# First attention: heads placed on two halves of the operand partitions, one head per score unit

### Which function is being tuned?

```python
x = x + attn_a(layernorm(x))   # 32 query heads, 8 key/value heads, head size 8, rotary, causal
x = x + ffn(layernorm(x))      # silu(gate) * up, inner size 1024
x = x + attn_b(layernorm(x))   # 16 heads of 16, biases, causal
x = x + ffn(layernorm(x))
```

```python
scores = jnp.einsum('bhqd,bhkd->bhqk', q, k) / jnp.sqrt(jnp.float32(8))
scores = jnp.where(causal, scores, -jnp.inf)
out = jnp.einsum('bhqk,bhkd->bhqd', jax.nn.softmax(scores, axis=-1), v)
```

### What was edited?

Each head pair of a group gets its own half of the partitions: heads 0 and 1 on rows 0 to 63, heads 2 and 3 on rows 64 to 127. The keys are held in both halves. The zero rows and the rows of maxima lie at 48 to 63 of each half. The S units, which held up to four heads in one bank, now hold one head each, with one or two query tiles side by side, and consecutive units take heads 0, 2, 1, 3. The two matmuls of a T piece take one head of each half, into two banks. The operand loads become twice as many DMAs, as do the loads of maxima. Units per group go from 38 to 40; the number and widths of the matmuls and of the reductions stay. GpSimd fills KT with one constant and a QT of half the size.

```diff
 MAX_ROW = 96
+HEAD_ROWS = P // 2
+MAX_A = HEAD_ROWS - PARTS
...
-LOADS_A = len(Q_RUNS_A) + len(K_RUNS_A)
+LOADS_A = 2 * (len(Q_RUNS_A) + len(K_RUNS_A))
...
+HEAD_ORDER = (0, 2, 1, 3)
...
-    for i in range(TILES):
-        full = i // 4
-        if full:
-            units += [(i, 0, [h], 0, NT) for h in range(HG)]
-        w = (i % 4 + 1) * P
-        if 2 * w <= NT:
-            n = NT // w if w != 3 * P else 1
-            units += [(i, full, list(range(h, h + n)), full * NT, w) for h in range(0, HG, n)]
-        else:
-            units += [(i, full, [h], full * NT, w) for h in range(HG)]
+    for c in range(CHUNKS):
+        first = c * CHUNK
+        if c:
+            for i in range(first, first + CHUNK):
+                units += [(c, h, [(i, 1, 0, NT, False)]) for h in HEAD_ORDER]
+        for tiles in ((first + 3,), (first, first + 2), (first + 1,)):
+            segments = [(i, 2 * c, c * NT, (i - first + 1) * P, True) for i in tiles]
+            units += [(c, h, segments) for h in HEAD_ORDER]
...
-            QT = att_a_sb("QT", [P, 3, CHUNKS, HG, NT], BF16)
+            QT = att_a_sb("QT", [P, 3, CHUNKS, HG // 2, NT], BF16)
...
+                        for top in range(2):
+                            for part, n, row in Q_RUNS_A:
+                                row += top * HEAD_ROWS
+                                sp.dma_start(QT[row:row + n * DA, g % 3, c, :, :],
+                                             src[part * DA:(part + n) * DA, 2 * top:2 * top + 2, t]).then_inc(done, 16)
+                            for part, n, row in K_RUNS_A:
+
+                                row += top * HEAD_ROWS
+                                sp.dma_start(KT[row:row + n * DA, g, t],
+                                             scratch_a[head + part * DA:head + (part + 1) * DA, t].unsqueeze(0)
+                                             .broadcast_to([n, DA, NT])).then_inc(done, 16)
...
-                sp.wait_ge(s_in.pad, 3)
+                sp.wait_ge(s_in.pad, 2)
...
+            nc.gpsimd.memset(KT[:, :, :].bitcast(F32), ONES_PAIR).then_inc(s_in.pad, 1)
             nc.gpsimd.memset(QT[:, :, :, :, :].bitcast(F32), 0.0).then_inc(s_in.pad, 1)
-            nc.gpsimd.memset(KT[0:MAX_ROW, :, :].bitcast(F32), 0.0).then_inc(s_in.pad, 1)
...
-                    for x0, h in enumerate(heads):
-                        dst = PS[:, bank, x0 * w:(x0 + 1) * w]
-                        last = nc.tensor.matmul(dst, QT[0:MAX_ROW, g % 3, i // CHUNK, h, i % CHUNK * P:(i % CHUNK + 1) * P],
-                                                KT[0:MAX_ROW, g, k0:k0 + w], start=True, stop=True)
+                    top = h // 2 * HEAD_ROWS
+                    rows = slice(top, top + MAX_A)
+                    at = 0
+                    for i, _, k0, w, _ in segments:
+                        q = i % CHUNK * P
+                        last = nc.tensor.matmul(PS[:, bank, at:at + w], QT[rows, g % 3, i // CHUNK, h % 2, q:q + P],
+                                                KT[rows, g, k0:k0 + w], start=True, stop=True)
+                        at += w
...
-                    for h in (2 * half, 2 * half + 1):
-                        last = nc.tensor.matmul(PS[:, h, off:NT], KT[:, g, j * P:(j + 1) * P],
-                                                QT[:, g % 3, c, h, off:NT],
+                    for top in range(2):
+                        rows = slice(top * HEAD_ROWS, (top + 1) * HEAD_ROWS)
+                        last = nc.tensor.matmul(PS[:, 2 * half + top, off:NT], KT[rows, g, j * P:(j + 1) * P],
+                                                QT[rows, g % 3, c, half, off:NT],
                                                 start=True, stop=True)
```

More of the change, by code:

```diff
@@ L84, in max_units @@
     units = []
-    for i in range(TILES):
-        full = i // 4
-        if full:
-            units += [(i, 0, [h], 0, NT) for h in range(HG)]
-        w = (i % 4 + 1) * P
-        if 2 * w <= NT:
-            n = NT // w if w != 3 * P else 1
-            units += [(i, full, list(range(h, h + n)), full * NT, w) for h in range(0, HG, n)]
-        else:
-            units += [(i, full, [h], full * NT, w) for h in range(HG)]
+    for c in range(CHUNKS):
[6 more added lines that the diff above has]
+            units += [(c, h, segments) for h in HEAD_ORDER]
     return units
 UNITS = max_units()
-UNITS_OF_CHUNK = [[n for n, u in enumerate(UNITS) if u[0] // CHUNK == c] for c in range(CHUNKS)]
+WIDTH = [sum(w for _, _, _, w, _ in segments) for _, _, segments in UNITS]
+UNITS_OF_CHUNK = [[n for n, u in enumerate(UNITS) if u[0] == c] for c in range(CHUNKS)]
 def attention_a_plan():
@@ L113, in spread @@
     def spread(units, steps):
-        size = [len(UNITS[n][2]) * UNITS[n][4] for _, n in units]
+        size = [WIDTH[n] for _, n in units]
         width = [NT - OFF[s] for _, s in steps]
@@ L152, in attention_a_plan @@
         whole.append(piece)
-        now += {"S": len(UNITS[n][2]) * UNITS[n][4] if what == "S" else 0, "T": 2 * (NT - OFF[n // 2 % STEPS]),
+        now += {"S": WIDTH[n] if what == "S" else 0, "T": 2 * (NT - OFF[n // 2 % STEPS]),
                 "V": 4 * (NT - OFF[n % STEPS]), "O": 2 * NT, "W": 2 * DIM, "Y": 4 * KC * DIM}[what]
@@ L237, in hybrid_layer @@
         mask_wide = sb("mask_wide", [P, NT])
-        mx = sb("mx", [P, CHUNKS + 1, CHUNK, HG])
-        neg_rest = sb("neg_rest", [P, HG, CHUNK])
-        neg_m = sb("neg_m", [P, PARTS, HG, CHUNK], BF16)
+        mx = sb("mx", [P, CHUNKS + 1, HG, CHUNK])
+        neg_rest = sb("neg_rest", [P, 2, 2 * CHUNK])
+        neg_m = sb("neg_m", [P, 2, PARTS, 2 * CHUNK], BF16)
         mT = sb("mT", [PARTS * HG * CHUNK, P], BF16)
@@ L365, in load @@
                         t = slice(c * NT, (c + 1) * NT)
[L366 to L373, removed]
+                        for top in range(2):
[8 more added lines that the diff above has]
+                                             .broadcast_to([n, DA, NT])).then_inc(done, 16)
                 def load_max(g, c):
                     sp.wait_ge(s.mT_copied, CHUNKS * g + c + 1)
-                    sp.dma_start(QT[MAX_ROW:MAX_ROW + PARTS, g % 3, c, :, :].rearrange("r h t -> r (h t)"),
-                                 mT[:, :]).then_inc(s.m_loaded, 16)
+                    for top in range(2):
+                        row = top * HEAD_ROWS + MAX_A
+                        n = PARTS * 2 * CHUNK
+                        sp.dma_start(QT[row:row + PARTS, g % 3, c, :, :].rearrange("r h t -> r (h t)"),
+                                     mT[top * n:(top + 1) * n, :]).then_inc(s.m_loaded, 16)
                 def load_weights(n):
@@ L590, in copy_mT @@
                     wait(act, s.mT_ready, n + 1)
-                    wait(act, s.m_loaded, 16 * n)
+                    wait(act, s.m_loaded, 2 * 16 * n)
                     bank = RING[TURN["M", g, c] % len(RING)]
@@ L826, in reduce_unit @@
                 def reduce_unit(g, n):
-                    i, half, heads, k0, w = UNITS[n]
-                    c = i // CHUNK
+                    c, h, segments = UNITS[n]
                     if n in (UNITS_OF_CHUNK[0][0], UNITS_OF_CHUNK[1][0]):
                         wait(dve, s.negated, CHUNKS * (g - 1) + c + 1)
+                    if segments[0][-1]:
+                        wait(dve, s.s_reduced, len(UNITS) * g + n - 1)
                     wait(dve, s.s_ready, len(UNITS) * g + n + 1)
@@ L833, in reduce_unit @@
                     bank = RING[TURN["S", g, n] % len(RING)]
-                    if k0 + w == (i + 1) * P:
-                        for x0, h in enumerate(heads):
-                            wait(dve, s.s_reduced, len(UNITS) * g + n - 1)
-                            last = nc.vector.tensor_tensor_reduce(
[L839 to L843, removed]
@@ L844, in reduce_unit @@
-                    nc.vector.tensor_reduce(mx[:, c + half if c else 0, i % CHUNK, heads[0]:heads[-1] + 1],
-                                            PS[:, bank, 0:len(heads) * w].rearrange("p (h k) -> p h k", k=w),
-                                            axis=AX_X, op=ALU.max).then_inc(s.s_reduced, 1)
+                    at = 0
+                    for i, slot, k0, w, diagonal in segments:
+                        src = PS[:, bank, at:at + w]
+                        top = mx[:, slot, h, i % CHUNK:i % CHUNK + 1]
+                        if diagonal:
+                            last = nc.vector.tensor_tensor_reduce(
+                                out=masked[:, (len(UNITS) * g + n) % 2, at:at + w], in0=src, in1=mask_wide[:, NT - w:],
+                                scale=1.0, scalar=NEG, op0=ALU.add, op1=ALU.max, accum_out=top)
+                        else:
+                            last = nc.vector.tensor_reduce(top, src, axis=AX_X, op=ALU.max)
+                        at += w
@@ L848, in negate_max @@
+                    last.then_inc(s.s_reduced, 1)
                 def negate_max(g, c):
                     n = CHUNKS * g + c
```

(17 more changed lines are left out.)

### What does the profiler show before the change?

One profiled execution on the slowest core, in us unless ns is written; L12 is line 12 of the kernel. 1 busy time (PEld: TensorE's weight loads), 2 busy tenths in 40 slices (PEclk: granted clock), 3 DMA queues, 4 the chain that ended last, 5 costly groups with the idle time before them and its releaser, 6 DMA issues.

```text
span 557.7 us, 8786 instructions; the slowest of 8 cores (552.0 to 557.7 us)
## 1 busy us (share of the span) xinstructions
PE 450.9 (81%) x3072; PEld 235.9 (42%) x3072; DVE 366.2 (66%) x1117; ACT 275.5 (49%) x415; POOL 88.4 (16%) x104
## 2 busy tenths in 40 slices
PE   0676868999999999999989998999664332498778
PEld 0342222333333333333224778889432100155577
DVE  7997879998999899999704374354445454453133
ACT  1372324566767576766786352251778201065532
POOL 9200110231414141413121000001400000000000
PEclk9995779999999999999999998999888666598979
DMA  7133100020101010110000000000025251000000
GB/s 221 40 90 104 49 21 28 10 70 8 59 19 57 21 53 24 50 28 3 0 3 1 1 1 1 0 1 0 15 43 93 80 109 66 20 3 3 1 1 19
DMA packets 27659, 19.75 MB, mean 35 GB/s; under 512 B 14560, under 2 KB 25696, under 8 KB 27424
## 3 DMA queue, kind: packets, MB, share of 16 engines
q1 hardware_dynamic: 26304, 18.74, 12.3%
q10 hardware_dynamic: 1312, 0.46, 0.3%
HBM read 14.65 MB, written 4.33 MB: 34 GB/s over the span
## 4 chain that ended last, share of the span: by engine, by line
PE 56%; DVE 19%; DMA 7%; ACT 7%; issue 7%; SPq 3%; DVEq 0%; ACTq 0%
PE PS L1313 15%; PE PS L1220 11%; PE PS L1187 8%; PE PS L1204 8%; DVE mx L844 5%; DMA KT_B<-scratch_k 4%; DVE masked L838 3%; DVE parts L731 2%; DVE xn L716 2%; ACT parts L557 2%; PE PS L1442 2%; PE PS L1430 2%; SPq L417 2%; PE PS L1228 2%; PE PS L1271 1%
## 5 line engine op out<-in xcount | busy, mean ns | idle before, releaser
L601 ACT ACTIVATE work<-PS 128x1024 f32<-128x1024 f32 (+1 forms) x192 | 146.9, 812 | 84.8 <-PE PS L1204 83.8
L838 DVE CUSTOM_DVE_ANT_0 masked<-PS,mask_wide 128x128 bf16<-128x128 f32 (+3 forms) x256 | 112.9, 485 | 13.2 <-PE PS L1187 11.7
L1187 PE MATMUL PS<-KT,QT 96*128 96x512 bf16 (+3 forms) x384 | 110.6, 347 | 7.2 <-DVE mx L844 3.5
L1204 PE MATMUL PS<-QT,KT 128*128 128x512 bf16 (+3 forms) x384 | 93.0, 333 | 2.7 <-ACT work L601 1.5
L844 DVE TENSOR_REDUCE mx<-PS 128x1 f32<-128x512 f32 x128 | 83.1, 684 | 8.3 <-PE PS L1187 8.0
L1220 PE MATMUL PS<-work,V 128*32 128x512 f32 (+3 forms) x768 | 82.9, 505 | 0.6 <-POOL work L512 0.2
L512 POOL TENSOR_SCALAR_AFFINE_SELECT work<-work 128x512 f32<-128x512 f32 x64 | 40.6, 635 | 224.8 <-ACT work L601 224.8
L1187 PEld LDWEIGHTS PS<-KT,QT 96*128 96x128 bf16 x384 | 32.2, 99 | 88.6 <-DVE mx L838 38.8
L1204 PEld LDWEIGHTS PS<-QT,KT 128*128 128x128 bf16 x384 | 35.1, 99 | 30.9 <-ACT work L601 6.8
L1416 PE MATMUL PS<-KT_B,QT_B 128*128 128x512 bf16 x48 | 20.9, 521 | 26.7 <-DMA KT_B<-scratch_k 25.1
L937 DVE TENSOR_TENSOR h_sb<-gate_sb,PS 128x512 f32<-128x512 f32 (+1 forms) x24 | 14.3, 598 | 34.6 <-ACT gate_sb L632 34.5
(11 more groups left out here) (128 smaller groups left out, 706.3 us busy)
## 6 DMA issues: line engine op xcount, KB each, us to landing
scratch_a<-attn_mem SPq DMA_DIRECT2D x4, 512.0 KB, 3.3
w_piece<-in_w_gate_up SPq DMA_DIRECT2D x8, 256.0 KB, 2.5
QT<-scratch_a SPq DMA_DIRECT2D x16, 96.0 KB
scratch_k<-attn_mem SPq DMA_DIRECT2D x8, 192.0 KB, 3.8
KT_B<-scratch_k SPq DMA_DIRECT2D x2, 576.0 KB
x<-in_x SPq DMA_DIRECT2D x2, 512.0 KB, 6.7
QT<-scratch_a SPq DMA_DIRECT2D x16, 64.0 KB
w_piece<-in_w_down SPq DMA_DIRECT2D x4, 256.0 KB, 3.0
```

Source lines behind the costliest of these rows:

```text
L601: nc.scalar.activation(PT[:, step % 3, 2 * half:2 * half + 2, off:NT], PS[:, 2 * half:2 * half + 2, off:NT], ACT.Exp, scale=SCALE_A).then_ ...
L838: last = nc.vector.tensor_tensor_reduce(out=masked[:, (len(UNITS) * g + n) % 2, x0 * w:(x0 + 1) * w], in0=PS[:, bank, x0 * w:(x0 + 1) * w] ...
L1187: last = nc.tensor.matmul(dst, QT[0:MAX_ROW, g % 3, i // CHUNK, h, i % CHUNK * P:(i % CHUNK + 1) * P], KT[0:MAX_ROW, g, k0:k0 + w], start= ...
L1204: last = nc.tensor.matmul(PS[:, h, off:NT], KT[:, g, j * P:(j + 1) * P], QT[:, g % 3, c, h, off:NT], start=True, stop=True)
```

### How long did it take before?

| what | value |
|---|---|
| time, median of 3 (lowest, highest) | 558.2 us (558.08, 558.31) |
| profiled execution, its own time | 559.46 us |
| its span on the slowest core (all cores) | 557.7 us (552.0 to 557.7) |
| granted TensorE clock, mean of each core | 0.896 to 0.910 |
| busy over the span | TensorE 81%, VectorE 66%, ScalarE 49%, GpSimd 16% |
| stretch 40 to 65 us (first scores) | TensorE busy 17.41 of 25, clock 0.66; VectorE 19.84 |
| stretch 80 to 280 us (groups 0 to 7) | TensorE busy 193.9 of 200, VectorE 182.1 |
| line 1187 (S scores) | 384 matmuls, 110.6 us busy |
| line 1204 (T scores) | 384 matmuls, 93.0 us busy |
| line 1220 (values) | 768 instructions, 82.9 us busy |
| chain of waits, shares by engine | TensorE 56%, VectorE 19%, DMA 7%, ScalarE 7% |

### Faster or slower?

The edit cost 6.9% of the run time.

The changed kernel takes 597.03 us (median of 4 runs, 596.51 to 599.11) against 558.25 us before: a ratio of 1.069, 95% interval 1.067 to 1.071. The spans of the cores go from 552.0 to 557.7 us to 579.0 to 595.6 us. The profile after shows core 3, that of before core 7.

The account below looks back on a forecast made before the run. VectorE, 93% busy, was taken as a floor under the first attention, with TensorE close. 558.2 - 7 (VectorE's waits) - 1.5 (T pieces) - 1.5 (first scores) + 3 (load issue) = 551 us, 8 times in 10 between 542 and 561.

Parts of the forecast that it names:

- In steady state this is hidden: SyncE's issue of six more loads per chunk, up to 3.9 us each time, was to cost nothing after the first scores.
- a lower clock as a danger: TensorE with less to do might be granted a lower clock and lose its gain: about 562 us; slower overall 0.20.
- The halves work at once: Both array halves working together: each T pair 0.4 us instead of 0.6, some 4 to 8 us of a group's TensorE time gone.
- VectorE then waits less, 7 us: First attention, 80 to 280 us: 60% of VectorE's 5.7% waiting for score units was to come back, 7 us.
- The 5.7% of waiting: VectorE's 9.2 us of waiting for score units from TensorE between 100 and 260 us, before the change.
- Shorter T pieces give 1 to 2 us at the end: From 280 to 300 us, with VectorE nearly idle and ScalarE busy, shorter T pieces were to save 1 to 2 us.
- Plus 2 to 4 us at the start: Ahead of the first scores, SyncE's longer issue of loads lies on the path and was to add 2 to 4 us.
- The first scores, made at a low clock, give 1 or 2 us: The first scores, made while TensorE's clock is low, were to save another 1 or 2 us.
- the case that the halves don't overlap or that the clock falls: No overlap in practice, or TensorE's clock lowered, while longer load issue stays: about 562 us; slower overall 0.20.

### Why was the prediction wrong?

The forecast was 551 us, and between 542 and 561 us; the changed kernel took 597.0 us, against 558.25 us before.

**The main cause.** The change doubles the operand loads from 6 to 12 for each group and chunk, and SyncE issues them one after another between two points that the kernel's order fixes. The issue for a group takes 13.5 us instead of 6.8. They are queued behind the load of a group's maxima, and the next group's first score unit waits for all of them. Before, that unit started 11.8 us after the maxima's load began, and the operands had landed about 2.7 us ahead of it. (An estimate: the last issue ended at 126.75 us, the unit started at 130.94, and from the end of the issue to the unit that waited for it the changed kernel took 1.5 us.) The extra issue is 6.7 us for the operands and 0.7 for a second load of maxima: 7.4 us against 2.7 us to spare. TensorE then stood still for 5.15 us in the group read. Four measurements show that this is the cause. The changed kernel with the same loads issued earlier took 562.3 us, 34.7 us less. The kernel before with its loads split in two, and nothing else, took 597.4 us in one run, and 565.6 us with these loads issued earlier. And within the changed kernel a group took 33.9 to 34.2 us on the even cores, where three query loads were mostly issued in 1.05 to 1.20 us, and 35.2 to 35.7 us on the odd cores, where they mostly took 1.35 to 1.42 us.

**"In steady state this is hidden": the step that failed.** The prediction counted up to 3.9 us of issue for each chunk, charged 3 us of it once, ahead of the first scores, and put it at nothing in every later group. The size was near: 13.5 - 6.8 = 6.7 us for two chunks, against 7.8. But it was called hidden without a look at where in the group the loads stand and when they are first needed. A timeline of SyncE beside the first score unit would have shown the 2.7 us. That issue fits into a group (13.5 of 28.7 us) says nothing: it lies between two events of the same group, in a loop, so lateness isn't made up but comes again in each group. A group took 35.8 us instead of 28.7, and the first attention ended 43.3 us later.

**The clock made each wait dearer.** The prediction named a lower clock as a danger, as the result of less work. In the group read it came behind the wait: TensorE was idle from 141 to 146 us, and from 146 to 151 the granted clock was 0.50 (1.2 GHz), after 1.00 (2.4 GHz) from 132 to 141. Two value steps took 1.93 us each instead of 1.06, about 1.7 us of the 1.9 that a group lost beyond the 5.15 us wait.

**"The halves work at once": right, but worth less than expected.** A pair of 512-column matmuls on the two halves took 0.39 us instead of 0.60. The Trainium skill's page "TensorEngine Tiling (Array Packing)", in Key Properties, says that different tiles can execute in parallel; the trace agrees, by this 0.39 us. The prediction had 4 to 8 us of a group's TensorE time go; with the loads issued early its busy time fell by 2.6 us, from 28.2 to 25.6 us.

**"VectorE then waits less, 7 us": wrong.** With the loads issued early, the changed kernel had a group every 28.6 us, as before with 28.7, while TensorE was busy for 43.75 of 50 us instead of 48.93. VectorE was busy for 47.02 of 50, and before for 46.70. Its wait for score units, which was to shrink, did not: 5.6 us from 130 to 230 us, against 5.8 us before. With the overlap taken back out of that kernel, the pair took 0.60 us again and the time was 563.2 us against 562.3, with overlapping intervals. The 5.7% of waiting in the kernel before was read as time that a faster TensorE would give back. Of it nothing came that these runs can tell from zero. Why the last 6% of VectorE's idle time stays is argued only: the ring holds three banks, and TensorE takes the pieces in a fixed order, so that a value step of 1.06 us still stands between units. The same page of the Trainium skill, in PSUM Bottleneck, says that "Tiling speeds up TensorE but not PSUM evacuation"; the 28.6 us of the group agree.

**"Shorter T pieces give 1 to 2 us at the end": not seen.** With early loads the changed kernel was 7.6 us behind at the second load of maxima of group 5 (236.09 against 228.47 us) and 7.4 us behind at the last transposes: 0.3 us won.

**"Plus 2 to 4 us at the start": near on the slowest core, but for another reason.** The first load of maxima began at 53.26 us before, 1.7 us later in the changed kernel (54.96) and 3.0 us later with early loads (56.21). These are the slowest cores; averaged over eight cores it began 0.6 us later in both. The longer issue alone costs more: with it on the kernel before, the same load began 5.9 us later, and 4.7 us on average. What lay between was overlooked in the diff. GpSimd's fill of the operand buffers is shorter, 11.7 instead of 18.0 us to its end, and VectorE's four normalisations beside it took 3.52 us instead of 11.35. The first operand load was issued at 33.5 to 37.7 us on the cores of the kernels with the short fill and at 38.2 to 39.6 us on those with the long one. No run changed the fill alone.

**"The first scores, made at a low clock, give 1 or 2 us": the wrong sign.** With early loads the changed kernel needed 26.4 us from the load of the first maxima of group 1 to that of the second, at clock 0.74, where the kernel before needed 21.9 us at clock 1.00. Without the overlap it was 26.7 us at 0.67. With the full height of the array and the doubled, early loads it was 21.9 us at 1.00. Over all cores it was 23.2 to 26.9 us in the two kernels with half-height operands and 21.9 us in the two others. The low clock thus came with the half-height operands or the new units, and not with the overlap or the loads; these two were not told apart.

**The sum, put right.** To the end of the first attention, the changed kernel with early loads was 7.4 us behind (315.17 against 307.81 us): about 3.5 us from the start, and about 4.5 us from the stretch at low clock, with under 1 us won back over the rest. That is the slowest core; averaged over the eight it was 3.9 us behind, 1.2 and 2.8 us of it from these two. Its 562.3 us is what the prediction gave for the case that the halves don't overlap or that the clock falls, about 562 us; the agreement is in part luck, since the halves did overlap. In the changed kernel as it stands the loop of loads brings the 7.4 us to 43.3 us.

### What carries over to other kernels?

- Price an added DMA twice: its issue time on the engine that issues it, and the time to spare between the event behind which it is queued and its first reader. Whether the queue is idle for half of each period is not the question.
- Of two nearly full engines the one with the higher busy share need not set the period. In a group of 28.7 us TensorE was busy for 28.2 us and VectorE for 26.7, and yet a tenth off TensorE changed nothing. Try the price of an engine's time, by giving it more or less work, before paying for it with something else.
- A layout change that doubles the partition ranges may double the loads, as here; then move their issue ahead in the same edit. The Trainium skill's page "DMA: Bandwidth & Descriptors", in Rules for kernel authors, advises one transfer over all partitions in place of two to disjoint halves; here the price of the second was issue time, on the core shown 0.47 us for a load of queries and 0.65 us for one of keys.

### What did the runs show of the hardware?

- The issue of a load did not get cheaper with its size. Three query loads took 1.44 us with 96, 64 and 32 KB before and 1.42 us with 48, 32 and 16 KB after; three key loads took 1.95 us whether they held 512 columns or, in the kernel before with split loads, 256 (1.96 us).
- Even and odd cores issue at different speeds. In the kernel before and in the changed one, three query loads mostly took 1.05 to 1.22 us on the even cores and 1.35 to 1.44 us on the odd ones; three key loads mostly took 1.85 to 1.92 us and 1.92 to 1.98 us.
- Beside a fill on GpSimd, VectorE's normalisation of 128x256 elements took 2.8 us each over four, against 0.41 us with no fill running (at 21.5 us in the changed kernel). The Trainium skill's page "SBUF — State Buffer", in the section on its two separate sides, says that the two engines share a pair of ports as an exclusive lock, which a VectorE instruction takes in its two-port modes. The trace agrees in so far as the four end at 18.5 us, just after the last fill at 18.0; which mode they ran in it does not show.
- In the stretch between the two loads of maxima of group 1 (between 91 and 122 us), the kernels with half-height matmuls had clocks of 0.74 and 0.67 with TensorE busy for 22.96 of 26.4 us and 24.95 of 26.7; those with full height had 1.00 with 20.43 and 20.49 of 21.9 us. The same busy share, 93%, came with 0.67 and with 1.00. The clock differs between cores of one execution: on core 3 of the changed kernel with early loads it was 0.87 in this stretch, which took 23.2 us.
